# An order written out item by item for maxima, scores and background work, without the single dummy products of the opening

## The chip, the cores and the metric

The kernel runs on one core of a Trainium2 chip. The metric is device microseconds from one execution of the whole program; runs of one kernel mostly agree within 0.3%. TensorE (PE) multiplies, VectorE (DVE) and ScalarE (ACT) work on what it leaves in PSUM, GpSimd (POOL) works in SBUF only, and SyncE (SP) does nothing here but issue transfers. Each engine runs its own instructions strictly in the order in which they were written and waits on semaphores for the others.

## The reference

Two layers, each with cross-attention, self-attention and a mixture of experts, on x (4 batches x 128 tokens x 128 channels) with a context of 4 x 2048 x 128:

```python
x = x + xattn0(layernorm(x), ctx, ctx)          # 16 heads of 8 channels, 2048 keys, softmax
x = x + attn0(layernorm(x))                     # 128 tokens, rotary, window mask
x = x + ffn0(layernorm(x))                      # router: softmax, top 2 of 8 experts, and a shared one; gelu, 512 wide
x = x + xattn1(layernorm(x), ctx, ctx, mask)    # as xattn0, with a mask of keys per batch
x = x + attn1(layernorm(x))                     # one key head for all, causal
x = x + ffn1(layernorm(x))                      # top 2 of 8, and two shared; silu(gate) * up, 176 wide
```

Nearly all the work is in the two cross-attentions: 4 batches x 16 heads x 128 queries x 2048 keys in each layer.

## The kernel before

**One list for all engines.** A Python list `PLAN` holds some 1800 items, such as `("score", n, half, kt, bank)`. Every engine walks the same list and does its share of each item, so the list sets each engine's order, and an item that an engine has no share in does not concern it. `PLAN` is `OPENING + units(0) + MIDDLE + units(1) + ENDING`. `OPENING`, `MIDDLE` and `ENDING` are written out by hand. `units(layer)` makes eight units (4 batches n, counted on to 7 in layer 1, times 2 halves of 8 heads), and the dictionary `AFTER` hangs background items behind named steps of them.

**A unit.** For 16 tiles of 128 keys, `score` multiplies keys by queries into a 128x1024 PSUM tile in two banks (L754; in layer 1 the mask is added first by a product, L750), ACT takes the exponential (L1063), and `pv` multiplies by the values two or three tiles later (L765). Beside that the row maxima of the next unit are made: `max` is one product of 128 queries by 512 keys into one of three PSUM tiles (L698), reduced by DVE (L1348; L1350 with the mask in layer 1). 32 `max` make a unit's maxima; then `xmax` negates them on DVE, `xshift` turns them (PE L720) and writes them into rows of the query operand (DVE L1377), so that the scores come out shifted. The next unit's scores wait for this. Six `max` of each unit run a unit earlier (`AHEAD`).

**The three PSUM tiles** `pT0`, `pT1`, `pX` are a ring: every `max`, projection, turn and stack claims the next one and waits until the claim three earlier is emptied. The two tiles `pS` are a second ring for scores, and for the first-layer experts' `up0`.

**Keys.** A batch's keys are projected in four chunks (`key`, PE L659, ACT L1035 and L1036), split into three bf16 parts (`split`, on DVE L1326 to L1330 or on POOL L1634 to L1638), and stacked by 48 transfers of 64 KB that SP issues (L1719). ACT's `key(n, 0)` waits until all 48 transfers of the batch before have landed, because they read the buffer that it writes.

**The opening.** Before the first unit, its maxima are made as 16 `wide` pairs (two products of 512 columns, L711, reduced at once by DVE, L1363). Between them stand 20 `warm` items, each a dummy product into an idle PSUM tile (L654); `warm 10` and `warm 6` stand earlier. POOL fills rows of the key stack with a constant (`fill kst 0`, L1662) and issues the first load of the mask (`mload 0`, L1684).

**The middle.** The experts of layer 0 in two groups of batches: `up0` (PE L881, ACT gelu L1148), `down0` (PE L897, DVE L1506), the last two self-attentions in between, and at the seam to layer 1 the routing of the second group: `route` (logits on PE L862, a chain of some 20 small operations on DVE from L1457 to L1486 with one exponential by ACT), then `gt`, which turns the gates on PE (L871). Near it stand `mask 0 1` (DVE L1338, the second half of the mask of batch 4), `mload 2` (POOL, waits for `mask 0 1`), `key 5`, `split 5` (all on POOL) and `xstack 1` (queries of layer 1).

**Between units of the last batch and the middle** `take 3` copies the sums out of PSUM (ACT L1071), `stk` copies key stacks of the self-attention into `kst_a` (ACT L1110, DVE L1288), and `kst_a[1]` lies in the buffer `mbf` that holds probabilities until the last `pv`.

The order of `max` within a unit comes from a rule: after each bank's `score`, the next one of the step's list.

```python
        todo = [("max", *following[ahead - 1], h, kc) for ahead, h, kc in MAXS.get(kt, ()) if ahead <= len(following)]
        for bank in range(2):
            out.append(("score", n, half, kt, bank))
            out += todo[:1]
            todo = todo[1:]
```

## Time and profile before

| | |
|---|---|
| median of 3 runs | 799.16 us (797.99 to 799.59) |
| the profiled execution | 797.62 us, of which the span from first to last instruction is 795.8 us |
| mean granted clock of TensorE | 0.979 of full speed |
| busy: PE, DVE, ACT, POOL | 742.2, 593.5, 448.1, 105.9 us |
| PE without work over the span | 53.6 us |

The stages lie, in the profile, at 0 to 57 us (opening and the start of the first unit), to about 290 us (units of layer 0), to 424 us (the middle), to 702 us (units of layer 1) and to the end (the ending). A busy PE is not a PE at its peak, as the granted clock can be 1.2 instead of 2.4 GHz in a stretch: the clock has to be read beside the busy time. A row's wait names what came last by the profile.

### The profile page before, as it was taken

Reading aid. Unit: us, or ns where it says so; the run is one execution under the profiler, and the core shown is the slowest. Engines: PE = TensorE matmul, PEld = TensorE weight load, DVE = VectorE, ACT = ScalarE, POOL = GpSimd, SP = SyncE. Lnnn points to the kernel's source line nnn. Section 1 sums busy time; section 2 is a strip of 40 time slices with the busy share of each in tenths; the row PEclk is TensorE's granted clock in tenths of the full one; section 3 lists DMA queues with packets and bytes.
Section 4 is the critical chain, followed back from the end, with each engine's and each line's share of the span. In section 5 each row is a group of like instructions: output and inputs, shape, how many; then the busy total and the mean of one; then the engine's idle time right before and its main releaser. Section 6 shows DMA issues by size and latency. Waiting matters only on the chain.

```text
span 795.8 us, 20446 instructions
## 1 busy us (share of the span) xinstructions
PE 742.2 (93%) x8214; PEld 477.8 (60%) x8214; DVE 593.5 (75%) x1475; ACT 448.1 (56%) x633; POOL 105.9 (13%) x116
## 2 busy tenths in 40 slices
PE   7879999999999999985998999999999999988878
PEld 3235655765566866762874566566656666655656
DVE  7989888889989456546588976987798777466645
ACT  4337676676665775564443556655655646645332
POOL 2711011020100014115003000300121000110000
PEclk9989999999999999998998999999999999999979
DMA  7643504505460000460006400262054210000000
GB/s 266 128 88 59 97 9 75 88 2 87 75 242 10 2 12 2 73 134 27 1 3 103 108 2 2 47 124 46 1 107 82 99 41 2 2 1 1 1 8 8
DMA packets 17088, 45.05 MB, mean 57 GB/s; under 512 B 6923, under 2 KB 7819, under 8 KB 16139
## 3 DMA queue, kind: packets, MB, share of 16 engines
q1 hardware_dynamic: 14979, 35.59, 22.5%
q0 software_dynamic: 1152, 4.19, 1.9%
q10 hardware_dynamic: 864, 3.96, 1.3%
q8 instruction: 66, 1.08, 0.6%
q14 instruction: 27, 0.22, 0.1%
HBM read 18.30 MB, written 0.26 MB: 23 GB/s over the span
## 4 chain that ended last, share of the span: by engine, by line
PE 78%; DVE 12%; SPq 4%; issue 3%; ACT 2%; DMA 1%; POOL 0%; DVEq 0%; ACTq 0%; POOLq 0%
PE pO L765 15%; PE pS L754 13%; PE pT L698 8%; PE pS L750 7%; PE pX L698 4%; SPq L1719 4%; PE pS L881 4%; PE pT L897 3%; PE pT L686 2%; PE pT L659 2%; PE pS L914 2%; PE pT L728 2%; DVE mx L1348 1%; PE pT L925 1%; PE pX L686 1%
## 5 line engine op out<-in xcount | busy, mean ns | idle before, releaser
L1063 ACT ACTIVATE p_sb<-pS 128x1024 f32<-128x1024 f32 x136 | 137.5, 1023 | 105.5 <-PE pS L754 104.2
L754 PE MATMUL pS<-qst,big 128*128 128x256 bf16 x1024 | 194.0, 274 | 0.1
L754 PEld LDWEIGHTS pS<-qst,big 128*128 128x128 bf16 x1024 | 95.6, 98 | 89.7 <-issue 20.6
L1350 DVE CUSTOM_DVE_ANT_0 pT<-pT,mbf 128x512 f32<-128x512 f32 x167 | 115.0, 706 | 26.1 <-PE pT L698 24.4
L698 PE MATMUL pT<-big,qst 96*128 96x512 bf16 x318 | 123.3, 388 | 4.1 <-DVE qst L1377 1.4
L1348 DVE TENSOR_REDUCE mx<-pT 128x1 f32<-128x512 f32 x151 | 99.2, 684 | 13.4 <-PE pT L698 12.3
L750 PE MATMUL pS<-identb,mbf 128*128 128x512 bf16 x256 | 98.5, 385 | 0.1
L1063 ACT ACTIVATE ctx_sb<-pS 128x1024 f32<-128x1024 f32 x64 | 65.3, 1024 | 44.7 <-PE pS L754 44.6
L1063 ACT ACTIVATE mbf<-pS 128x1024 f32<-128x1024 f32 x64 | 63.8, 1023 | 25.5 <-PE pS L754 25.2
L1350 DVE CUSTOM_DVE_ANT_0 pX<-pX,mbf 128x512 f32<-128x512 f32 x89 | 62.8, 705 | 18.8 <-PE pX L698 18.4
L765 PE MATMUL pO<-p_sb,v_sb 128*9 128x128 f32 x2048 | 68.4, 273 | 0.0
L698 PE MATMUL pX<-big,qst 96*128 96x512 bf16 x162 | 63.0, 389 | 3.0 <-DVE mx L1348 1.9
L765 PEld LDWEIGHTS pO<-p_sb,v_sb 128*9 128x9 f32 x2048 | 49.7, 90 | 17.2 <-issue 15.5
L1348 DVE TENSOR_REDUCE mx<-pX 128x1 f32<-128x512 f32 x73 | 49.9, 683 | 5.5 <-PE pX L698 4.4
L1634 POOL TENSOR_TENSOR kf<-kf,kp 128x512 f32<-128x512 f32 x14 | 16.3, 1167 | 237.6 <-ACT kf L1036 237.3
L881 PE MATMUL pS<-xnt,big 128*128 128x256 f32 x144 | 41.7, 395 | 2.4 <-ACT p_sb L1063 1.4
L698 PEld LDWEIGHTS pT<-big,qst 96*128 96x128 bf16 x318 | 30.9, 97 | 18.0 <-DVE mx L1348 3.8
L1159 ACT ACTIVATE ctx_sb<-pS 88x256 f32<-88x256 f32 x40 | 15.0, 379 | 40.5 <-PE pS L914 35.8
L1350 DVE DVE_READ_ACCUMULATOR2_ANT mx<- 128x1 f32 x256 | 35.9, 140 | 0.1
L750 PEld LDWEIGHTS pS<-identb,mbf 128*128 128x128 bf16 x256 | 25.3, 99 | 16.5 <-issue 13.1
L765 PE MATMUL pO<-ctx_sb,v_sb 128*9 128x128 f32 x1024 | 34.8, 273 | 0.0
L765 PE MATMUL pO<-mbf,v_sb 128*9 128x128 f32 x1024 | 34.5, 273 | 0.0
(276 smaller groups left out, 1206.7 us busy)
## 6 DMA issues: line engine op xcount, KB each, us to landing
big<-kp SPq DMA_DIRECT2D x384, 64.0 KB, 2.4
mraw<-in_mask POOLq DMA_DIRECT2D x8, 512.0 KB, 5.1
ctx_sb<-in_ctxt ACTq DMA_DIRECT2D x3, 1024.0 KB, 7.4
big<-in_w1t SPq DMA_DIRECT2D x1, 2304.0 KB
big<-in_w2t SPq DMA_DIRECT2D x1, 2304.0 KB
big<-in_wgu SPq DMA_DIRECT2D x1, 1760.0 KB
ctx_sb<-in_ctxt SPq DMA_DIRECT2D x4, 256.0 KB, 6.0
big<-in_wd SPq DMA_DIRECT2D x1, 880.0 KB
```

The lines of the kernel that those rows point to most:

```text
L686: ins = mm_(tile[:, i * 128:(i + 1) * 128], ctx_sb[:, a:a + 128], wx("wv"), start=True, stop=True)
L698: mm_(tile[:, :], qst[0:SHIFT, b, p, h % 2, :], kst[kst_no(n, half)][0:SHIFT, pair, kc * 512:(kc + 1) * 512], start=True, stop=True).then_ ...
L750: mm_(o, mb[:, n % 2, k], identb[:, None, :].to_broadcast([128, 4, 128]), start=True, stop=False, skip_group_check=True)
L754: ins = mm_(o[:, i * 256:(i + 1) * 256], kst[kst_no(n, half)][:, p, k], qst[:, b, half * PU + p, :, :], start=(layer == 0), stop=True, ski ...
L765: ins = mm_(out[32 * j:32 * j + VW, (g0 + g) * 128:(g0 + g + 1) * 128], vt[:, 4 * (g0 + g) + j, :], p[:, i, (4 * g + j) * 128:(4 * g + j + ...
L881: mm_(tile[:, 0:256], w1_sb[:, ORDER0[i], k * 128:(k + 1) * 128], xnt[:, columns(FG[0][g])], start=True, stop=True)\
L897: ins = mm_(tile[:, j * 128:(j + 1) * 128], hid0[g][i % 2][:, k, j * T:(j + 1) * T], w2_sb[:, ORDER0[i] * C0 + k, :], start=(j == 0 and k ...
L1063: nc.scalar.activation(p[:, i, :], tile[:, :], ACT.Exp).then_inc(free, 1)
L1348: v.tensor_reduce(mx[:, h, kc:kc + 1], tile[:, :], AX.X, ALU.max).then_inc(free, 1)
L1350: v.tensor_tensor_reduce(tile[:, :], tile[:, :], mb[:, n % 2, kc * 512:(kc + 1) * 512], 1.0, -3e38, ALU.add, ALU.max, mx[:, h, kc:kc + 1]) ...
L1634: order.step(g.tensor_tensor(f, f, kp[:, 0, ks], ALU.subtract))
L1719: sp.dma_start(kst[kst_no(n, half)][i * SLOT:(i + 1) * SLOT, p - half * PU, :], kp[p * SLOT:(p + 1) * SLOT, part, :]).then_inc(kst_loaded[ ...
```

## The change

- `maxima()` gives the items `wide`, `max`, `xmax` and `xshift` in one sequence, the same as before. The lists hold a placeholder `N` where the next one of them stands, and `expand` fills the placeholders in. `steps(layer)` gives `score` and `pv` in the order of before, and `AFTER`, written anew, puts the placeholders and the background items behind them.
- The 20 single `warm` items are gone. `warm 10` and `warm 6` stay.
- `mload 0` moves ahead of `val 0`, and `fill kst 0` behind the first `wide`.
- At most places in the units the order of `max` against `score` comes out as before; where it differs, it is by one or two items, and by three at the start of layer 1.
- In the middle, `mask 0 1` moves behind `route 0 1`, `key 5 2` ahead of `xstack 1 0`, `split 5 0` ahead of `fill ones`, `mload 2` behind `down0 1 0 2`; `apply (f, 0, 1)` moves ahead by four items, and some 40 others by one to four.
- `stk 1 0` stands ahead of `take 3` now. Both engines that copy the stacks of this group wait for the last `pv` of layer 0 first.

```diff
+N = None
 AFTER = {
-    ('max', 0, 1, 1, 3): [('key', 1, 0)],
-    ('max', 0, 1, 2, 1): [('split', 1, 0), ('key', 1, 1)],
+    ('score', 0, 0, 0, 1): [N, N, ('key', 1, 0), N, N],
+    ('score', 0, 0, 1, 1): [N, ('split', 1, 0), ('key', 1, 1), ('split', 1, 1)],
+    ('score', 0, 0, 2, 0): [N],
...
-    ('pv', 3, 1, 14): [('take', 3), ('stk', 1, 0)],
+    ('pv', 3, 1, 12): [('stq', 1, 7), ('stk', 1, 0)],
...
+    ('score', 4, 0, 0, 0): [N, N],
+    ('score', 4, 0, 0, 1): [N],
+    ('score', 4, 0, 1, 0): [N],
...
 OPENING = [
-    ('key', 0, 3), ('loads',), ('split', 0, 0), ('split', 0, 1), ('split', 0, 2), ('picks',), ('split', 0, 3), ('xq', 0), ('val', 0, 0),
-    ('val', 0, 1), ('val', 0, 2), ('val', 0, 3), ('fill', 'kst', 0), ('mload', 0), ('warm', 6), ('xstack', 0, 0), ('xstack', 0, 1), ('xstack', 0, 2),
-    ('xstack', 0, 3), ('wide', 0, 0), ('xstack', 0, 4),  ('warm', 1), ('wide', 0, 1), ('warm', 1), 
...
-    ('warm', 1), ('wide', 7, 0), ('warm', 1),  ('wide', 7, 1),  ('xmax', 0, 0), ('xshift', 0, 0),
+    ('key', 0, 3), ('loads',), ('split', 0, 0), ('split', 0, 1), ('split', 0, 2), ('picks',), ('split', 0, 3), ('xq', 0), ('mload', 0),
+    ('val', 0, 0), ('val', 0, 1), ('val', 0, 2), ('val', 0, 3), ('warm', 6), ('xstack', 0, 0), ('xstack', 0, 1), ('xstack', 0, 2), ('xstack', 0, 3),
+    N, ('fill', 'kst', 0), ('xstack', 0, 4), N, ('xstack', 0, 5), N, N, ('xstack', 0, 6),
+    N, ('xstack', 0, 7), N, N, N, 
+    N, N, N, N, N, N,
+    N, N, N, N, N, N, N, N, N, N,
...
 MIDDLE = [
-    ('xturn', 3), ('up0', 0, 0, 0), ('gt', 0), ('up0', 0, 0, 1), ('xback', 3), ('up0', 0, 0, 2), ('stk', 1, 1), ('up0', 0, 0, 3), ('stk', 1, 2),
+    ('take', 3), ('xturn', 3), ('up0', 0, 0, 0), ('up0', 0, 0, 1), ('stk', 1, 1), ('gt', 0), ('xback', 3), ('up0', 0, 0, 2), ('up0', 0, 0, 3),
...
-    ('turn', ('x', 1)), ('key', 5, 0), ('xq', 1), ('key', 5, 1), ('mask', 0, 1), ('fill', 'ones', 0), ('route', 0, 1), ('split', 5, 0),
-    ('xstack', 1, 0), ('xstack', 1, 1), ('key', 5, 2), ('gt', 1), ('split', 5, 1), ('key', 5, 3), ('mload', 2), ('xstack', 1, 2), ('xstack', 1, 3),
-    ('down0', 1, 0, 2), ('down0', 1, 0, 3), ('up0', 1, 1, 2), ('up0', 1, 1, 3), ('max', 4, 0, 0, 0), ('up0', 1, 2, 0), ('up0', 1, 2, 1),
+    ('apply', ('x', 1)), ('turn', ('x', 1)), ('key', 5, 0), ('xq', 1), ('key', 5, 1), ('split', 5, 0), ('route', 0, 1), ('key', 5, 2),
+    ('fill', 'ones', 0), ('mask', 0, 1), ('xstack', 1, 0), ('xstack', 1, 1), ('split', 5, 1), ('gt', 1), ('key', 5, 3), ('down0', 1, 0, 2),
+    ('xstack', 1, 2), ('mload', 2), ('xstack', 1, 3), ('down0', 1, 0, 3), ('up0', 1, 1, 2), ('up0', 1, 1, 3), N, N, ('up0', 1, 2, 0),
...
+def maxima():
+
+    yield from (("wide", h, j) for h in range(HU) for j in range(2))
+    yield from (("xmax", 0, 0), ("xshift", 0, 0))
...
+def steps(layer):
+
     out = []
...
+            out += [("score", layer * B + u // 2, u % 2, kt, bank) for bank in range(2)]
+            if kt % 2:
+                done = [divmod(u * KT + kt - back, KT) for back in (3, 2)]
+                out += [("pv", layer * B + v // 2, v % 2, k) for v, k in done if v >= 0]
...
+def expand(items):
+    following = maxima()
+    return [next(following) if item is N else item for item in items]
+
+
+PLAN = expand(OPENING + steps(0) + MIDDLE + steps(1) + ENDING)
...
                 if turn % 3 == 0:
                     for q in range(NP):
                         act.wait_ge(kst_loaded[q], 16 * NKD * B * (turn // 3 + 1))
+                elif turn == 1:
+                    act.wait_ge(*weighed(("x", LAST, 1, KT - 1)))
...
+                elif turn == 1:
+                    dve.wait_ge(*weighed(("x", LAST, 1, KT - 1)))
```

## Rows read from the trace of the kernel before

**Rows 1.** The page: each engine's busy time, share of the span and instructions.

```profile
PE 742.2 (93%) x8214; PEld 477.8 (60%) x8214; DVE 593.5 (75%) x1475; ACT 448.1 (56%) x633; POOL 105.9 (13%) x116
```

**Rows 2.** Stretches: length; PE, PEld, DVE, ACT, POOL busy; clock; DMA share; GB/s.

```profile
360.00:380.00 20.00, 10.38 (x54) 5.85 (x53) 13.12 (x30) 8.98 (x16) 12.83 (x13) 0.83 0.09 27
...
540.00:560.00 20.00, 20.00 (x259) 13.55 (x258) 13.71 (x40) 10.76 (x13) 0.00 (x0) 1.00 0.18 31
```

**Rows 3.** Waits of PE: who waited for whom, us in total, times, longest.

```profile
PE pT L871 <- DVE gates L1486: 7.5, 1, 7.5
```

**Rows 4.** Timeline of the opening: start, length, engine, instruction, idle before and releaser.

```profile
12.42 1.64 DVE L1326 TENSOR_TENSOR p_sb<-p_sb,kp 128x512 f32<-128x512 f32 x1
...
18.12 32.18 SPq L1719 DMA_DIRECT2D big<-kp  x48
...
25.29 18.19 DVE L1363 TENSOR_REDUCE mx<-pS 128x1 f32<-128x1024 f32 x16
...
26.81 0.61 PE L711 MATMUL pS<-big,qst 96*128 96x512 bf16 x2
...
35.24 0.73 POOL L1684 DMA_DIRECT2D mraw<-in_mask  x1 [0.31 <-POOL big L1662]
...
53.62 1.10 PE L659 MATMUL pT<-ctx_sb,ws_x 128*128 128x512 f32 x2 [0.63 <-ACT kf L1036]
```

**Rows 5.** Stretches of 1 us in the opening, columns as in rows 2.

```profile
38.00:39.00 1.00, 0.88 (x3) 0.16 (x3) 1.00 (x2) 0.00 (x0) 0.00 (x0) 1.00 1.00 401
...
43.00:44.00 1.00, 0.00 (x0) 0.00 (x0) 0.48 (x1) 0.00 (x0) 0.00 (x0) 1.00 0.56 94
...
45.00:46.00 1.00, 0.91 (x2) 0.00 (x1) 1.00 (x1) 0.00 (x0) 0.00 (x0) 0.50 0.74 123
...
51.00:52.00 1.00, 1.00 (x3) 0.20 (x2) 0.35 (x1) 0.26 (x1) 0.00 (x0) 0.62 0.79 135
```

**Rows 6.** Timeline around the second routing.

```profile
362.89 1.64 DVE L1338 TENSOR_SCALAR mbf<-mraw 128x1024 bf16<-128x1024 int32 x1
...
364.45 0.16 DVE L1457 TENSOR_REDUCE r1c<-pT 128x2 f32<-128x16 f32 x1
...
365.56 0.17 DVE L1453 TENSOR_TENSOR kf<-kf,r1c 128x16 f32<-128x16 f32 x1
...
366.69 0.81 DVE L1453 TENSOR_TENSOR kf<-kf,r1c 128x16 f32<-128x16 f32 x1
...
367.76 0.59 POOL L1684 DMA_DIRECT2D mraw<-in_mask  x1 [0.30 <-POOL kp L1638]
367.95 1.64 DVE L1453 TENSOR_TENSOR kf<-kf,r1c 128x16 f32<-128x16 f32 x1
368.38 1.16 POOL L1634 TENSOR_TENSOR p_sb<-p_sb,kp 128x512 f32<-128x512 f32 x1
...
369.62 0.63 DVE L1474 SCALAR_TENSOR_TENSOR kf<-kf,cst 128x16 f32<-128x16 f32 x1
...
370.49 0.99 DVE L1453 TENSOR_TENSOR kf<-kf,r1c 128x16 f32<-128x16 f32 x1
...
372.19 1.01 PE L871 MATMUL pT<-cst,gates 128*9 128x128 f32 x4 [7.45 <-DVE gates L1486]
```

**Rows 7.** Stretches of 1 us at the second routing.

```profile
369.00:370.00 1.00, 0.00 (x0) 0.00 (x0) 0.96 (x2) 0.00 (x0) 0.94 (x2) 0.60 0.86 139
...
376.00:377.00 1.00, 1.00 (x9) 0.90 (x8) 0.67 (x2) 1.00 (x3) 0.34 (x1) 0.99 0.00 0
```

**Rows 8.** Timeline at the start of layer 1's units.

```profile
421.81 0.61 PE L698 MATMUL pT<-big,qst 96*128 96x512 bf16 x1 [0.45 <-DVE mx L1350]
```

**Rows 9.** Timeline at three small seams.

```profile
186.05 0.39 PE L698 MATMUL pT<-big,qst 96*128 96x512 bf16 x1 [0.96 <-DMA big<-kp]
...
289.95 0.26 ACT L1110 CAST mbf<-pX 96x128 bf16<-96x128 f32 x1
...
351.88 0.49 PE L642 MATMUL pX<-cst,xn 128*128 128x128 f32 x2 [0.31 <-DVE xn L1233]
```

More of the change, by code:

```diff
@@ new lines @@
+    ('score', 5, 0, 1, 0): [N],
+    ('score', 5, 0, 1, 1): [N],
+    ('score', 5, 0, 2, 0): [N],
+    ('score', 5, 0, 2, 1): [N, ('take', 4), ('split', 6, 0), ('key', 6, 1)],
+    ('score', 5, 0, 3, 0): [N],
+    ('score', 5, 0, 3, 1): [N],
+    ('pv', 5, 0, 1): [('split', 6, 1), ('xturn', 4)],
+    ('score', 5, 0, 4, 0): [N],
+    ('score', 5, 0, 4, 1): [N, ('key', 6, 2)],
+    ('score', 5, 0, 5, 0): [N],
+    ('score', 5, 0, 5, 1): [N],
+    ('pv', 5, 0, 3): [('split', 6, 2), ('key', 6, 3)],
@@ L377 @@
+    ('up0', 1, 7, 0), N, ('up0', 1, 7, 1), N, ('down0', 1, 6, 2), N, ('down0', 1, 6, 3), ('up0', 1, 7, 2), N, ('up0', 1, 7, 3), N, N,
+    ('up0', 1, 8, 0), ('fill', 'kst', 1), N, ('up0', 1, 8, 1), N, ('down0', 1, 7, 2), N, ('down0', 1, 7, 3), N, ('up0', 1, 8, 2), ('up0', 1, 8, 3),
+    N, N, ('exp table',), ('down0', 1, 8, 2), N, ('down0', 1, 8, 3), N, N, N, N, N, N, N,
 ]
```

629 lines of the change are left out of this document (466 added, 163 removed), and 27 rows, old and new, of tables (ENDING, MIDDLE).

## The prediction

> **What bounds the kernel now.** I read the page first. TensorE is busy in 742.2 of 795.8 us [rows 1], so 53.6 us are all that any order can win, short of a faster clock. The table of stretches says where they are not: in the units of layer 1 PE is busy in 20.00 of 20 us at full clock [rows 2], and a list that puts the same instructions in another order there wins nothing. In the middle PE works 10.38 of 20 us, at a mean clock of 0.83 [rows 2]. The waits of PE name the reason, the longest single one of the kernel: 7.5 us for `gates` [rows 3]. The timeline shows the work behind that wait, a chain of small operations on DVE from 364.45 us on [rows 6]. The opening is the other place: DVE reduces 16 wide pairs in 18.19 us, 1.14 each, while SP takes 32.18 us to issue the 48 stack transfers of batch 0 [rows 4]. PE then waits 0.63 us for ACT's `key 1 0` at 53.62 [rows 4], and that wait is the end of SP's chain: whatever starts the 48 issues later moves this point by as much, and whatever delays the maxima by less than 0.63 us moves nothing.
>
> **What the change does not touch.** I counted both lists item by item. No product, reduction or exponential is added or removed but the 20 single dummies. In the units the maxima stand against the scores as before, or one or two places off, with three at the start of layer 1. So for the 280 us of layer 1's units [rows 2] and for most of layer 0's I put nothing. The ending's items keep their order on each engine but for exchanges that no engine sees: nothing.
>
> **The opening.** A dummy product is half of a pair of 0.61 us [rows 4], some 0.3 us, and all 20 are 6 us of PE. They lie beside DVE: a pair takes PE 0.61 us and DVE 1.14 us, so taking them out frees PE only to wait. Gain 0. What they might have held up is the clock. The clock was at 0.50 at 45 to 46 us, after a stretch in which PE had nothing to do, and was full again within 51 to 52 [rows 5]: it fell even with the dummies there. I take this to stay so: 0. At half clock throughout, a pair would take PE up to 1.22 us, 0.08 above DVE's 1.14, or 1.3 us over 16 pairs, of which 0.63 are hidden: upper bound 0.7, beside what a clock that returns late would cost (a rival below).
>
> `mload 0` goes from 35.24 us to just behind `xq 0`, to about 13.6 us (an estimate from the neighbours in the list). There DVE makes the splits (1.64 us at 12.42) after which SP can begin its issues at 18.12 [rows 4]. On POOL only `fill kst 0` stood before it and now stands behind; its rows are wanted by the first scores, far later. Two costs are possible. First, DVE may stand while POOL issues, 0.73 us [rows 4]: between 0 and 0.73. Second, its 512 KB, which at the 401 GB/s of 38 to 39 us [rows 5] take 1.3 us, may come ahead of the context or the first stack transfers: between 0 and 1.3. On the other side, the DMA is free of it at 38 us, but SP's issues pace the stacks there: gain 0. I take +0.6 (0 to +2.0), most of the first, as the row that follows lies nearest.
>
> At 367.95 an operation of DVE with two inputs in SBUF, 16 elements wide, took 1.64 us; the same line took 0.17 at 365.56 [rows 6]. It began while POOL issued a transfer (367.76 to 368.35) and ended only with POOL's next operation, at 369.54. The Trainium skill ("SBUF — State Buffer", "Who interferes with whom") has it that such operations of VectorE and GpSimd's reads share one port pair and lock each other out, and that writing descriptors goes by the other side of it. By that rule the issue alone does not hold DVE, and the opening term would be +0.1 and the whole 0.5 us less; the row, which stood 0.43 us before POOL's operation had even begun, speaks rather for a hold by the issue too.
>
> **The second routing.** This is the main term. Before: mask (1.64 us on DVE, from 362.89), chain from 364.45, PE released at 372.19 [rows 6]. After, `mask 0 1` stands behind the route, so the chain starts about 1.55 us earlier, at 362.9. That alone is not worth 1.55. Four of its operations are overlong, 0.81, 1.64, 0.63 and 0.99 us instead of 0.17, each ending with an operation of POOL's splits [rows 6]. The split that runs from 364.06 to 367.47 is there in both lists, and I let the chain run against it: its operations at about 364.1 and 365.8 are held in turn, and the one that took 0.81 ends at 367.50 again. The early start is eaten by the split. But then POOL's next item is `mload 2`, which waits for `mask 0 1`, now behind the chain; so the issue at 367.76 and the split from 368.38 on move behind the chain, and the last three overlong operations become short: 1.47 + 0.46 + 0.82 = 2.75 us. The gates are ready at about 369.4, PE resumes at 369.5 instead of 372.19: −2.7. Ends: 0, if POOL's split runs on as before; −4.9, if nothing holds the chain (3.4 of overlong time and 1.5 of start).
>
> What is late next: the mask, 1.64 us, now sits ahead of DVE's emptying of `xstack 1 0`, which ended at 372.95 before and would end at 369.4 + 1.64 + 0.87, at 371.9. The third claim of the ring behind it, `down0 1 0 2`, needs that tile; PE comes there after `gt` and `key 5 3` at about 372.6, so this costs nothing, or 0.8 us if PE is at full clock. POOL's `split 5 2` is 3 us late; its transfers are wanted only by layer 1's second batch.
>
> The clock: the granted clock fell within 369 to 370, after PE had stood since 364.7, and was full again at 376 [rows 7], 3.8 us after PE resumed. After, PE stands from about 363.7 to 369.5, so I expect it to fall again, and to return as long after the start of work as before: 0. If it returns at 376 as before, 2.7 us more are worked at half: +1.4. If it doesn't fall, the half of 3.8 comes back: −1.9.
>
> **Small places.** At the start of layer 1 three maxima fewer stand ahead of the first score; PE waited 0.45 us for DVE there [rows 8]: −0.4 (0 to −0.5). `apply (f, 0, 1)` stands four items earlier, and PE's wait of 0.31 at 351.88 [rows 9] can go: −0.3 (0 to −0.3). `stk 1 0` now stands ahead of `take 3`, so ACT copies a stack, 0.26 us [rows 9], before the sums that the turn waits for: +0.2 (0 to +0.3). At 186.05 a maximum waits 0.96 us for the stacks' transfers [rows 9], and it now stands ahead of a score that covered part of that: +0.4 (0 to +0.6).
>
> **The sum.** +0.6 − 2.7 + 0 − 0.4 − 0.3 + 0.2 + 0.4 = −2.2 us, on the profiled execution's 797.62 us (a span of 795.8 and 1.8 around it): 795.4. That execution lies 1.54 below the median of the runs, 799.16, which is the level to forecast: 797.0.
>
> **The rivals.** *The clock stays up at the gates.* With PE idle 1.75 us less, 5.8 instead of 7.5, the clock might not fall: 797.0 − 1.9 = 795.1, and down to 793.5 if the chain is also freer than I let it be. Against it: the fall came some 4.5 us into the idle time. Chance 0.15.
>
> *The gain is given back.* The list only permits the early gates; if POOL's split still runs beside the chain's tail (its items may not wait as I read them), the −2.7 goes, and what is left is about zero: 799.2. The same end is reached if the clock returns at 376 whatever PE does (+1.4) and the mask's 0.8 us comes to bear: 797.0 + 2.2 = 799.2. For it: half of the 7.45 us is bound by things that the change does not take away. Chance 0.23.
>
> *Slower: the opening without dummies.* If single products between the pairs were what let the clock be full at 51.76, it stays at 1.2 GHz longer. PE is busy all through 51 to 52 [rows 5], so each us at half costs 0.5. One more stretch as long as the one from 44.94 to 51.76, 6.8 us, costs 3.4, and the slow pairs 0.7: 799.16 − 2.2 + 4.1 = 801.1. It decides from 7.6 us of extra half clock on, or 6.2 with the pairs' 0.7. For it: PE is busy 0.88 of 38 to 39 with dummies, and without them some 0.54 of the time (0.61 of 1.14). Against it: the clock fell with the dummies too, after idle time that they did not fill (PE did nothing in 43 to 44 [rows 5]). Chance 0.20. The Trainium skill ("TensorE: Matmul & The Clock Gate", "What's actually happening") calls the throttled state the default, which activity releases; by that rule dropping the dummies tends to this rival.
>
> **The numbers.** A measurement here tells from no change what exceeds about 0.2%, 1.6 us: faster is below 797.6, slower above 800.8. The forecast has a chance of 0.42 and a range of its own of 795.5 to 798.6, seven tenths of it on the faster side. Faster: 0.29 + 0.15 = 0.44. Same: 0.13 of the forecast, 0.21 of the given-back case and 0.02 of the slower one, 0.36. Slower: 0.18 + 0.02 = 0.20. The range runs from 793.5, where the free chain and the full clock meet, to 801.5, just past the slower case.
>
> **What would show it.** Right: PE's wait for `gates` falls from 7.5 to about 5.7 us and ends near 369.5 less what the opening lost; in the chain one or two operations are overlong, not four, and POOL is idle beside its last 2 us. The 16 wide pairs still take 18.2 us; SP's issues start 0 to 0.7 us later; the clock is at half from about 45 to 52. Wrong: SP's first issue moves by more than 1 us, the clock in 52 to 58 is 0.50, the clock at the gates stays full, or the units of layer 1 take another time than before.

## The result: 7.6 us faster, where 1.4 to 2.2 were forecast

The changed kernel takes 790.83 us in the median of six runs (789.45 to 792.01), against 798.42 us for the kernel before in six runs (797.74 to 799.59). The ratio is 0.9901, with a 95% interval of 0.9888 to 0.9915. The direction was forecast, the size was not: 797.0 us was predicted (2.2 below the 799.16 that it started from, 1.4 below the 798.42 measured here), and 793.5 was the lower end of the range. The profiled execution takes 789.45 us, 8.17 less than that of before, and its span is 787.6 us, 8.2 less.

The two traces are best compared by landmarks that both have. DVE's last step of a unit's maxima (`mneg`), ACT's `take` and the end of the routing chain stand once per unit, and the difference of their starts, the drift, shows where the gain came: a negative change is time won. This table is worked out from the two timelines (time before, time after minus before):

| landmark | before, us | drift, us | change of it in the stretch ending there |
|---|---|---|---|
| `mneg` of the opening | 44.42 | +0.35 | +0.35 |
| `mneg` of layer 0's sixth unit | 186.77 | +0.76 | +0.41 |
| `take 3`, end of layer 0's units | 289.47 | −0.27 | −1.03 |
| first `key 5` on ACT, ahead of the routing | 359.30 | −1.17 | −0.90 |
| end of the routing chain | 371.87 | −4.81 | −3.64 |
| `mneg` of layer 1's first unit | 418.89 | −4.80 | +0.01 |
| `mneg` of the next | 451.18 | −6.63 | −1.83 |
| `take 7`, end of layer 1's units | 701.25 | −7.96 | −1.33 |
| end of the span | 795.8 | −8.2 | −0.2 |

The page of after shows that PE's busy time fell by 5.8 us, from the 742.2 of [rows 1]. Only 1.9 of it lie in the opening, where the 20 dummies are gone (34.45 to 32.59 us up to `mneg`; of this PE works 7.59 us at half clock, against 3.29 before). The rest is the same products in less busy time.

```profile
PE 736.4 (94%) x8194; PEld 477.1 (61%) x8194; DVE 590.1 (75%) x1475; ACT 448.0 (57%) x633; POOL 106.6 (14%) x116
```

**The second routing.** The waits of PE have the answer to [rows 3]: 4.9 us instead of 7.5.

```profile
PE pT L1203 <- DVE gates L1822: 4.9, 1, 4.9
```

The timeline of after around it, to be held against [rows 6] (start, length, engine, instruction):

```profile
361.73 0.16 DVE L1793 TENSOR_REDUCE r1c<-pT 128x2 f32<-128x16 f32 x1
...
362.85 0.17 DVE L1789 TENSOR_TENSOR kf<-kf,r1c 128x16 f32<-128x16 f32 x1
...
363.52 1.15 POOL L1970 TENSOR_TENSOR p_sb<-p_sb,kp 128x512 f32<-128x512 f32 x1
...
363.88 0.82 DVE L1789 TENSOR_TENSOR kf<-kf,r1c 128x16 f32<-128x16 f32 x1
...
365.16 0.27 DVE L1789 TENSOR_TENSOR kf<-kf,r1c 128x16 f32<-128x16 f32 x1
...
365.87 0.81 DVE L1789 TENSOR_TENSOR kf<-kf,r1c 128x16 f32<-128x16 f32 x1
...
367.27 0.69 DVE L1674 TENSOR_SCALAR mbf<-mraw 128x1024 bf16<-128x1024 int32 x1
367.39 1.01 PE L1203 MATMUL pT<-cst,gates 128*9 128x128 f32 x4 [4.86 <-DVE gates L1822]
...
368.52 0.59 POOL L2020 DMA_DIRECT2D mraw<-in_mask  x1 [1.88 <-DVE mbf L1674]
```

The chain runs from 361.73 to 367.24, 5.5 us instead of the 7.6 from 364.45 to 372.05. POOL's `mload 2` now stands at 368.52, behind the mask, and nothing of POOL's runs between 366.65 and there. Two operations are still long at 0.8 us, each until POOL's operation beside it ends. The clock fell here as it had before [rows 7]; it came back in the second of these two microseconds, that is after PE had worked again since 367.39 (columns as in [rows 2]).

```profile
364.00:365.00 1.00, 0.00 (x0) 0.00 (x0) 0.93 (x3) 0.28 (x1) 0.94 (x2) 0.94 0.00 0
...
371.00:372.00 1.00, 1.00 (x7) 0.88 (x5) 0.00 (x0) 0.71 (x2) 0.94 (x1) 0.65 0.66 270
```

**The opening.** In the timeline of after, for [rows 4]:

```profile
14.49 0.73 POOL L2020 DMA_DIRECT2D mraw<-in_mask  x1 [0.31 <-POOL kp L1974]
14.50 0.69 DVE L1666 TENSOR_TENSOR kp<-p_sb,kp 128x512 bf16<-128x512 f32 x1
...
17.27 0.69 DVE L1666 TENSOR_TENSOR kp<-p_sb,kp 128x512 bf16<-128x512 f32 x1
...
18.05 31.32 SPq L2055 DMA_DIRECT2D big<-kp  x48
...
25.29 18.55 DVE L1699 TENSOR_REDUCE mx<-pS 128x1 f32<-128x1024 f32 x16 [0.82 <-PE pS L1043]
...
36.84 1.03 PE L1043 MATMUL pS<-big,qst 96*128 96x512 bf16 x2 [0.19 <-DVE mx L1699]
```

SP begins as early as before and is done 0.9 us sooner. A pair takes PE 1.03 us at half clock, still less than DVE's 1.16, and the 16 maxima take 0.36 us more. The clock stands at half from about 33.8 to 54.3 us instead of from 44.9 to 51.8 [rows 5]; these are stretches of 2 us, in the first the fall and in the last the return:

```profile
32.00:34.00 2.00, 1.16 (x4) 0.24 (x4) 2.00 (x3) 0.00 (x0) 2.00 (x1) 0.95 0.61 103
34.00:36.00 2.00, 1.57 (x4) 0.26 (x4) 2.00 (x3) 0.00 (x0) 0.81 (x1) 0.50 0.61 107
...
54.00:56.00 2.00, 2.00 (x12) 1.11 (x10) 1.78 (x3) 1.53 (x3) 0.00 (x0) 0.93 0.00 0
```

### The profile page after: what moved, and what is told of

It is laid out like the page before. It is cut to its first block, busy times and chain, and to the rows that moved or that the text cites. A ratio compares the mean times of both kernels' runs of the same rounds, so it can differ in the third digit from the quotient of the medians.

```text
span 787.6 us, 20415 instructions
## 1 busy us (share of the span) xinstructions
PE 736.4 (94%) x8194; PEld 477.1 (61%) x8194; DVE 590.1 (75%) x1475; ACT 448.0 (57%) x633; POOL 106.6 (14%) x116
## 4 chain that ended last, share of the span: by engine, by line
PE 75%; DVE 17%; issue 3%; ACT 2%; DMA 1%; SPq 0%; POOL 0%; DVEq 0%; ACTq 0%; POOLq 0%
PE pO L1097 14%; PE pS L1086 13%; PE pT L1030 8%; PE pS L1082 7%; PE pX L1030 4%; DVE mx L1684 4%; PE pT L1229 3%; PE pS L1213 3%; PE pT L1018 3%; DVE mx L1699 2%; PE pT L991 2%; PE pS L1246 2%; PE pX L991 1%; PE pT L1060 1%; DVE qst L1713 1%
## 5 line engine op out<-in xcount | busy, mean ns | idle before, releaser
L1086 PE MATMUL pS<-qst,big 128*128 128x256 bf16 x1024 | 191.2, 274 | 0.1
```

The lines of the kernel that those rows point to most:

```text
L1086: ins = mm_(o[:, i * 256:(i + 1) * 256], kst[kst_no(n, half)][:, p, k], qst[:, b, half * PU + p, :, :], start=(layer == 0), stop=True, ski ...
```

## The experiments

Most take the list of one of the two kernels and put a part of the other's in its place. Each time is the median of 4 to 12 runs; a ratio of 0.001 is 0.8 us.

**The second routing alone.** Before, with the changed list from `key 5 0` to the next experts (mask behind the route, `key 5 2` ahead of `xstack 1 0`, `fill ones` between two splits, `mload 2` behind `down0 1 0 2`).

```diff
-('mask', 0, 1), ('fill', 'ones', 0), ('route', 0, 1), ('split', 5, 0), ('xstack', 1, 0), ('xstack', 1, 1), ('key', 5, 2),
-('gt', 1), ('split', 5, 1), ('key', 5, 3), ('mload', 2), ...
+('split', 5, 0), ('route', 0, 1), ('key', 5, 2), ('fill', 'ones', 0), ('mask', 0, 1), ('xstack', 1, 0), ('xstack', 1, 1),
+('split', 5, 1), ('gt', 1), ('key', 5, 3), ('down0', 1, 0, 2), ('xstack', 1, 2), ('mload', 2), ...
```

> The kernel before, with the changed list for the stretch around the second routing alone (from stats of batch group 1's gates to the first four chunks of layer 1's maxima: mask 0 1 behind the route, fill ones between split 5 0 and split 5 1, mload 2 later, key 5 2 earlier). Theory: the gates come early because POOL no longer runs beside the tail of DVE's chain; PE's wait for them falls from 7.45 to about 4.9 us and the kernel gains 3.6 us, about 794.8 against 798.4. Rival: the gain there depends on what the other stretches shift (the phase of the clock), and alone the stretch gives 2.5 us or less.

Measured: 794.44 against 798.27 us, ratio 0.9954 (0.9937 to 0.9970), so −3.7 us (−2.4 to −5.0). In its trace the wait for the gates is 4.9 us, and from `take 3` to the end of the chain it gains 3.73 us. The theory holds; this is nearly half of the whole gain.

**The mask alone.** Before, with `mask 0 1` behind the route and nothing else: the case whose working the prediction gives.

```diff
-('mask', 0, 1), ('fill', 'ones', 0), ('route', 0, 1), ('split', 5, 0),
+('fill', 'ones', 0), ('route', 0, 1), ('mask', 0, 1), ('split', 5, 0),
```

> The kernel before, with mask 0 1 alone moved behind the route (nothing else of the change; fill ones stays ahead of split 5 0). Theory: this is the case that the prediction worked out; the chain starts 1.5 us earlier and runs against split 5 1, while mload 2 and split 5 2 wait for the mask; gates 2.7 us earlier and the kernel 2.7 us faster, 795.6. Rival: the mask alone is the whole gain of the stretch, as split 5 1 holds the chain no longer than in the changed kernel: 3.7 us, 794.6. A second rival: the earlier gates meet a half clock that lasts as long as before, 1.3 us or less.

Measured: 794.80 against 797.69 us, ratio 0.9961 (0.9946 to 0.9975), −3.1 us (−2.0 to −4.3). The interval holds 2.7 as well as 3.7. The trace speaks for the first rival: from `take 3` to the end of the chain it gains 3.56 us, where the whole changed stretch gains 3.73, and the chain takes 5.5 us, as in the changed kernel. It also shows why the working came out too small. The first two-input operation of the chain that POOL could hold ends before POOL starts:

```profile
363.49 0.16 DVE L1461 TENSOR_REDUCE r1c<-pT 128x2 f32<-128x16 f32 x1
...
364.61 0.17 DVE L1457 TENSOR_TENSOR kf<-kf,r1c 128x16 f32<-128x16 f32 x1
364.66 1.15 POOL L1638 TENSOR_TENSOR p_sb<-p_sb,kp 128x512 f32<-128x512 f32 x1
...
365.02 0.83 DVE L1457 TENSOR_TENSOR kf<-kf,r1c 128x16 f32<-128x16 f32 x1
...
368.83 0.17 DVE L1490 TENSOR_TENSOR gates<-kf 128x16 f32<-128x16 f32 x1
```

The one at 364.61 begins 0.05 us ahead of POOL's first operation and takes 0.17 us; the prediction had it begin as that operation did and wait for its end, over a microsecond. Up to the end of the chain the rest of the changed stretch adds no more than 0.2 us to the mask's part.

**POOL kept free of the chain.** The changed kernel, with `mload 2` (which waits for the mask) and `fill ones` ahead of `split 5 1`, so that POOL stands through the chain.

```diff
-('key', 5, 2), ('fill', 'ones', 0), ('mask', 0, 1), ('xstack', 1, 0), ('xstack', 1, 1), ('split', 5, 1), ('gt', 1),
-... ('xstack', 1, 2), ('mload', 2), ('xstack', 1, 3),
+('key', 5, 2), ('mask', 0, 1), ('xstack', 1, 0), ('xstack', 1, 1), ('mload', 2), ('fill', 'ones', 0), ('split', 5, 1), ('gt', 1),
+... ('xstack', 1, 2), ('xstack', 1, 3),
```

> The changed kernel, with mload 2 (which waits for mask 0 1, behind the chain) and fill ones put ahead of split 5 1 on POOL, so that POOL does nothing beside the chain after split 5 0. Theory: the three operations still overlong in the changed kernel (0.82, 0.27, 0.81 us instead of 0.17) become short, the gates come 1.4 us earlier and the kernel is 1.4 us faster, 789.4 against 790.8. Rival: the overlong operations are not POOL's doing, or PE meets the mask, which now ends later than the gates' use, or split 5 1 to 5 3 come late for the stacks: 790.8 or slower.

Measured: 792.23 against 797.69 us, ratio 0.9914 (0.9891 to 0.9938), with runs from 788.66 to 794.38. The time does not tell it from the changed kernel. The trace does what the theory says of the chain: from `take 3` to the end of the chain it gains 5.9 us where the changed kernel gains 4.5. But this execution had lost 2.5 us by its first units and did not gain at the start of layer 1 (below). With the old opening the same edit was measured again; that is the last experiment.

**The start of layer 1 alone.** Before, with the changed list from the end of the middle to the seventh score of the first unit: three maxima fewer ahead of the first score.

```diff
-... ('max', 4, 1, 0, 2), ('max', 4, 1, 0, 3), ('max', 4, 1, 1, 0), ('max', 4, 1, 1, 1), ('score', 4, 0, 0, 0),
-('max', 4, 1, 1, 2), ('score', 4, 0, 0, 1), ('max', 4, 1, 1, 3), ('score', 4, 0, 1, 0), ...
+... ('max', 4, 1, 0, 2), ('score', 4, 0, 0, 0), ('max', 4, 1, 0, 3), ('max', 4, 1, 1, 0), ('score', 4, 0, 0, 1),
+('max', 4, 1, 1, 1), ('score', 4, 0, 1, 0), ('max', 4, 1, 1, 2), ...
```

> The kernel before, with the changed list for the start of layer 1's first unit alone (three maxima fewer ahead of the first score). Theory: the earlier score fills PE where it waited for DVE, and the half clock that follows ends sooner (it lasted from 420.4 to 427.2 us before and from 415 to 418.6 after): 1.8 us gained, 796.6 against 798.4. Rival: the order alone is worth the 0.4 us of the wait removed, and the shorter half clock came from the 4.8 us by which everything ahead had shifted: 798.0.

Measured: 796.29 against 798.27 us, ratio 0.9976 (0.9962 to 0.9990), −1.9 us (−0.8 to −3.0), and 1.84 us in the trace between the same two landmarks as above. The theory holds: nothing ahead of this place was changed here. And in the trace of the second routing alone this place comes 4.0 us earlier with its old order, the half clock lasts 6.8 us as before, and nothing is gained (+0.05), so the shift is not the cause. The stretches show what happens. First the kernel before:

```profile
420.00:422.00 2.00, 0.80 (x2) 0.21 (x2) 1.72 (x4) 0.00 (x0) 1.13 (x1) 0.60 0.63 105
422.00:424.00 2.00, 1.90 (x5) 0.51 (x5) 2.00 (x7) 0.00 (x0) 2.00 (x1) 0.50 0.65 107
424.00:426.00 2.00, 2.00 (x8) 1.01 (x7) 1.77 (x6) 0.10 (x1) 2.00 (x1) 0.50 0.62 107
426.00:428.00 2.00, 2.00 (x10) 1.03 (x9) 1.25 (x3) 0.98 (x2) 1.78 (x1) 0.69 0.62 102
```

Then the changed kernel:

```profile
416.00:418.00 2.00, 2.00 (x6) 0.67 (x7) 1.84 (x5) 0.00 (x0) 1.94 (x1) 0.52 0.72 115
418.00:420.00 2.00, 2.00 (x9) 1.05 (x8) 1.96 (x7) 0.83 (x1) 2.00 (x1) 0.63 0.59 102
420.00:422.00 2.00, 2.00 (x14) 1.13 (x12) 2.00 (x7) 1.22 (x2) 2.00 (x1) 1.00 0.61 100
```

The third number from the end is the clock. Before, PE has two products in 420 to 422, and the clock is at half from about 420.4 to 427.2. After, PE has work all through from 416 on, and the clock is full again at about 419.5. Some 3.4 us less at half are 1.7 us, nearly the whole gain. It is not certain in each execution. The old start has the long half clock in all eight traces that have it, the new one in three of twelve. The changed kernel itself, in another execution:

```profile
416.00:418.00 2.00, 1.43 (x5) 0.44 (x5) 1.72 (x6) 0.00 (x0) 1.57 (x1) 0.76 0.61 103
418.00:420.00 2.00, 1.97 (x6) 0.89 (x7) 1.96 (x7) 0.47 (x1) 2.00 (x1) 0.50 0.59 98
420.00:422.00 2.00, 2.00 (x8) 1.05 (x7) 1.48 (x4) 0.56 (x1) 2.00 (x1) 0.50 0.67 109
422.00:424.00 2.00, 2.00 (x8) 0.83 (x7) 0.96 (x3) 1.02 (x1) 1.34 (x1) 0.53 0.59 98
```

There the half clock lasts from about 417.0 to 423.9, and the landmarks show no gain at this place (+0.03 instead of −1.83).

**Both together.** Before, with the changed list from the second routing to the start of layer 1: the two diffs above, and the experts between them, where single maxima change places with an `up0` or a `down0`.

> The kernel before, with the changed list from the second routing to the first scores of layer 1 (the two parts measured alone at -3.7 and -1.9, and the stretch of experts between them). Theory: they add up, -5.6 us, a ratio of 0.993. Rival: the two share one gain, as the start of layer 1 gains only by where the clock's fall comes to lie after the shift: -3.7, a ratio of 0.9954. A second rival: the experts between them add what is missing, a ratio of 0.991 or less.

Measured: 791.39 against 797.81 us, ratio 0.9930 (0.9908 to 0.9951), −5.6 us (−3.9 to −7.3): the two add up. In its trace they gain 3.72 and 1.81 us, and the experts between them lose 0.05.

**The units of layer 0 alone.** Before, with all items between the first score of layer 0 and its last one in the changed order; one place of many, the one with the row at 186.05 [rows 9]:

```diff
-('score', 2, 0, 13, 0), ('max', 3, 0, 0, 0), ('score', 2, 0, 13, 1), ('max', 3, 0, 0, 1), ('pv', 2, 0, 10), ('pv', 2, 0, 11),
+('max', 3, 0, 0, 0), ('score', 2, 0, 13, 0), ('score', 2, 0, 13, 1), ('pv', 2, 0, 10), ('pv', 2, 0, 11), ('max', 3, 0, 0, 1),
...
```

> The kernel before, with the changed list for the eight units of layer 0 alone. Theory: the traces of before and after drift apart by 0.6 to 1.3 us between 190 and 290 us, at single seams where a maximum or a transfer was late: 797.4 against 798.4. Rival: a steady unit can win nothing from another order, and the drift is what the shifted opening or the single execution made of it: within 0.3 us of 798.4.

Measured: 798.74 against 798.27 us, ratio 0.9998 (0.9987 to 1.0009). No gain by the time. The traces say that there is one, and that it is lost in other executions. Between the landmarks at 186.77 and 289.47 us, six of the eleven traces that have the new list gain 0.5 to 1.0 us, one nothing, and four lose 0.3 to 1.1. Those four are this kernel and three others, and in each the clock fell to half at about 192 us, after PE's waits between 188 and 191; in none of the nine traces with the old list did it fall there. From this experiment:

```profile
190.00:192.00 2.00, 0.73 (x4) 0.37 (x3) 1.86 (x5) 0.78 (x2) 0.00 (x0) 1.00 0.67 107
192.00:194.00 2.00, 1.98 (x35) 1.35 (x36) 1.85 (x3) 1.02 (x1) 0.00 (x0) 0.77 0.70 115
194.00:196.00 2.00, 2.00 (x15) 1.07 (x7) 1.23 (x3) 0.14 (x1) 0.00 (x0) 0.50 0.25 41
```

**The units of layer 1 alone,** from the middle of the first one to the last score; one place of many:

```diff
-('score', 6, 0, 7, 0), ('max', 6, 1, 5, 0), ('score', 6, 0, 7, 1), ('xback', 5), ('split', 7, 3), ('mask', 3, 0), ('max', 6, 1, 5, 1),
+('score', 6, 0, 7, 0), ('xback', 5), ('split', 7, 3), ('mask', 3, 0), ('max', 6, 1, 5, 0), ('score', 6, 0, 7, 1), ('max', 6, 1, 5, 1),
...
```

> The kernel before, with the changed list for the units of layer 1 alone, from the middle of their first unit on. Theory: the traces drift apart by 1.3 us between 451 and 701 us, in portions of 0.1 to 0.3 us at the places where PE goes from one kind of product to another or meets a turn; this list alone brings it: 797.1 against 798.4. Rival: a stretch in which PE is busy in 20.00 of 20 us wins nothing by order, and the drift was of that one pair of executions: within 0.3 us of 798.4.

Measured: 797.27 against 797.69 us, ratio 0.9993 (0.9984 to 1.0002), −0.6 us (−1.3 to +0.2), which alone tells nothing from no change. Its trace gains 1.54 us between the landmarks at 451.18 and 701.25, and each of the changed kernel's own traces 1.3 to 1.5. Behind `take 7` it loses 0.72 again, as the clock is at half there for 13.7 us instead of 10.2, and its span of 795.2 us is 0.6 below the 795.8 of before, which is what the time shows. PE has hardly any idle time in these units in either kernel; here from `take` to `take`, before and then after:

```profile
564.39:637.17 72.78, 72.46 (x866) 44.62 (x865) 61.13 (x174) 43.45 (x54) 9.79 (x13) 1.00 0.37 79
637.17:701.25 64.08, 63.79 (x919) 42.53 (x917) 41.84 (x126) 38.84 (x50) 2.72 (x6) 1.00 0.06 14
```

```profile
557.49:629.86 72.37, 72.21 (x866) 44.43 (x865) 61.40 (x174) 43.51 (x55) 9.95 (x13) 1.00 0.37 80
629.86:693.29 63.43, 63.22 (x919) 42.53 (x917) 41.81 (x126) 38.91 (x50) 2.73 (x6) 1.00 0.05 13
```

The same 866 and 919 products take 0.41 and 0.65 us less. This is the list's doing and not the execution's: all eleven traces with the new list gain 0.41 or 0.42 and 0.64 in these two stretches, and the eight others with the old one are within 0.01 of before. The idle time makes up only 0.16 and 0.08 us of the gain. The rest lies in the spacing of products that the profile counts as busy. Summed by the kind of product, from its start to the next one's, no kind gains more than 0.3 us. What makes the single spacings shorter was not settled.

**The opening's list alone** (no single dummies, `mload 0` behind `xq 0`, `fill kst 0` behind the first `wide`), in the kernel before; the next two diffs together are its edit.

> The kernel before, with the changed list for the opening alone (no single dummies, mload 0 earlier, fill kst 0 behind the first wide pair). Theory: PE at half clock from about 34 to 54.6 us instead of 45 to 51.8, but paced by DVE's maxima; SP's stack issues, 31.3 instead of 32.2 us, take away the wait at 53.6; 0.4 to 0.8 us slower, 799.0. Rival: the dummies cost something that the trace hides, and without them it is 0.5 us or more faster. A second rival: the clock returns much later in some executions, over 2 us slower.

Measured: 800.34 against 797.69 us, ratio 1.0033 (1.0021 to 1.0045): 2.6 us slower. That is more than the theory has and as much as its second rival, but not for the rival's reason: in its trace the clock is full again at 53.9 us, no later than the theory says. So it was taken apart.

**The kernel before without the 20 single dummies:**

```diff
-... ('warm', 1), ('wide', 0, 1), ('warm', 1), ('xstack', 0, 5), ('wide', 1, 0), ('warm', 1), ...
+... ('wide', 0, 1), ('xstack', 0, 5), ('wide', 1, 0), ...
```

> The kernel before without the 20 single dummies, and nothing else. Theory: the dummies kept the clock up between the wide pairs; without them it is at 1.2 GHz from the first third of the maxima to the first scores, and this alone is the 2 to 2.6 us that the opening's list cost: a ratio of 1.003. Rival: the maxima are paced by DVE at either clock, and the loss came from mload 0 and fill kst 0: a ratio of 1.000.

Measured: 799.83 against 798.16 us, ratio 1.0022 (1.0008 to 1.0035), +1.7 us.

**The kernel before with the two POOL items moved,** dummies kept:

```diff
-('xq', 0), ('val', 0, 0), ..., ('val', 0, 3), ('fill', 'kst', 0), ('mload', 0), ('warm', 6), ..., ('wide', 0, 0), ('xstack', 0, 4),
+('xq', 0), ('mload', 0), ('val', 0, 0), ..., ('val', 0, 3), ('warm', 6), ..., ('wide', 0, 0), ('fill', 'kst', 0), ('xstack', 0, 4),
```

> The kernel before with mload 0 behind xq 0 and fill kst 0 behind the first wide pair, dummies kept. Theory (dummies are the loss): 0 to 0.9 us faster, as SP's 48 issues take 31.3 instead of 32.2 us once POOL's load no longer runs beside them, and the wait of 0.63 at 53.6 goes: a ratio of 0.999 to 1.000. Rival (these two are the loss): 2 us slower, a ratio of 1.003.

Measured: 798.15 against 798.16 us, ratio 1.0005 (0.9992 to 1.0017). The loss comes with the dummies' absence: 1.7 us alone, whose interval (0.6 to 2.8) holds the 2.6 as well. Without them the clock falls some 11 us earlier; first the kernel without them, then the one with only POOL's items moved:

```profile
32.00:34.00 2.00, 1.39 (x4) 0.21 (x4) 2.00 (x2) 0.00 (x0) 2.00 (x1) 0.82 0.60 98
34.00:36.00 2.00, 1.71 (x5) 0.26 (x4) 1.99 (x3) 0.00 (x0) 1.69 (x2) 0.50 0.42 74
...
52.00:54.00 2.00, 2.00 (x7) 0.78 (x6) 0.55 (x1) 1.39 (x3) 0.00 (x0) 0.56 0.45 152
```

```profile
34.00:36.00 2.00, 1.86 (x8) 0.40 (x7) 2.00 (x3) 0.00 (x0) 0.90 (x1) 1.00 0.70 113
...
44.00:46.00 2.00, 1.09 (x3) 0.23 (x3) 1.29 (x4) 0.00 (x0) 0.00 (x0) 0.55 0.62 105
...
52.00:54.00 2.00, 1.43 (x7) 0.61 (x6) 1.63 (x3) 2.00 (x3) 0.00 (x0) 1.00 0.43 145
```

At 73.68 us, the `mneg` of the second unit, the first trails by 0.87 us and the second leads by 0.30. The half clock while DVE paces the maxima is nearly free; what costs in the opening is its last part, from about 51.0 to 53.8 us, when the first scores keep PE busy. That is about half of what this trace loses (1.6 us). Another 0.70 us goes between 371.87 and 451.18: around the gates, where nothing was changed, the clock is at half from 364.4 to 378.0 us, 13.7 us instead of 6.8 [rows 7]. Two of its stretches:

```profile
364.00:366.00 2.00, 1.93 (x10) 0.86 (x10) 1.79 (x3) 0.24 (x2) 1.92 (x2) 0.59 0.00 0
...
376.00:378.00 2.00, 2.00 (x13) 1.32 (x13) 0.87 (x2) 1.75 (x4) 0.34 (x1) 0.50 0.00 0
```

The trace of the opening's list alone has the same long half clock there (0.57 us lost), but so has that of the start of layer 1 alone, which keeps the dummies. That this half of the loss is the dummies' doing is not shown.

**The changed kernel with the dummies put back** (its other changes in the opening kept). The list of this run has `warm 10` twice as well, which its expectation does not name:

```diff
-('warm', 10), ('key', 0, 0), ...
+('warm', 10), ('warm', 10), ('key', 0, 0), ...
-... ('wide', 0, 1), ('xstack', 0, 5), ('wide', 1, 0), ('wide', 1, 1), ...
+... ('warm', 1), ('wide', 0, 1), ('xstack', 0, 5), ('warm', 1), ('wide', 1, 0), ('warm', 1), ('wide', 1, 1), ...
```

> The changed kernel, with the 20 single dummy products put back between the wide pairs. Theory: DVE's 16 wide maxima set the pace there, so the dummies are worth only what the clock does: with them it stays at full speed up to about 45 us and is back at 51.8 instead of 54.6, and the first unit comes 0.4 to 0.8 us sooner: 790.2 against 790.8 for the changed kernel. Rival: the dummies held PE and ACT up at the seam to the first scores, and putting them back costs 0.5 us or more.

Measured: 792.39 against 798.27 us, ratio 0.9914 (0.9898 to 0.9930), not told from the changed kernel. About the single dummies this says nothing, as the ten more at the start hold PE up. The first projection begins at 7.41 us instead of 5.73, and the opening's `mneg` comes 1.1 us later than in the changed kernel. The row of these dummies, first in the changed kernel and then here:

```profile
0.89 4.43 PE L986 MATMUL pX<-mhalf 128*8 128x512 bf16 x10 [0.89 <-POOL mhalf L2022]
```

```profile
0.89 6.60 PE L996 MATMUL pX<-mhalf 128*8 128x512 bf16 x20 [0.89 <-POOL mhalf L2032]
```

**The changed kernel with the whole old opening, and the changed kernel again,** on one chip; the edit is that of the two diffs above, the other way round:

> The changed kernel with the opening's list of the kernel before (the 20 single dummies, fill kst 0 and mload 0 in their old places). The opening's new list alone made the kernel before 2.6 us slower (ratio 1.0033, 1.0021 to 1.0045). Theory: that loss is in the changed kernel too, and its old opening makes it 2 to 2.6 us faster than the changed kernel, a ratio of 0.987 to the kernel before. Rival: the loss of the opening depends on how the half clock falls later, and in the changed kernel the opening costs what its trace shows, 0.4 to 0.8 us: a ratio of 0.989.

> The changed kernel again, beside the others on the same chip: a ratio of 0.990 to the kernel before. If the parts add up (the second routing -3.7, the start of layer 1 -1.9, the units of layer 1 -0.6, the units of layer 0 0, the opening +2.6), they make -3.6 us, and another 4 us lie in the first part of the middle or in how the parts meet.

Measured: 789.23 against 798.16 us with the old opening, ratio 0.9895 (0.9880 to 0.9910); the changed kernel 791.94, ratio 0.9925 (0.9901 to 0.9949). Measured once more side by side, later:

> The changed kernel with the old opening, again, now beside the two others on one chip. Theory: 1.5 to 2.4 us faster than the changed kernel, a ratio of about 0.989. Rival: the first measurement of the pair (0.9895 and 0.9925) was drawn apart by slow executions of the changed kernel, and the two are within 0.8 us.

> The changed kernel as control beside the two: a ratio of 0.990 to 0.9925 to the kernel before, as in its two measurements so far.

Measured: 790.41 (ratio 0.9909, 0.9887 to 0.9930) and 791.63 (0.9916, 0.9890 to 0.9942) against 798.82 us. Each time the old opening is ahead, by 2.7 and by 1.2 us, but the intervals overlap; over all their runs the medians are 790.32 us (eleven) and 791.06 (eighteen). Inside the changed kernel the loss is likely and not shown.

**The first part of the middle undone** in the changed kernel, from the end of layer 0's units to the second routing; one place of many:

```diff
-('down0', 0, 1, 1), ('stk', 1, 7), ('av', 2), ('up0', 0, 2, 2), ('swapk', 2),
+('down0', 0, 1, 1), ('up0', 0, 2, 2), ('stk', 1, 7), ('av', 2), ('swapk', 2),
...
```

> The changed kernel, with the list of the kernel before for the first part of the middle (from the end of layer 0's units to the second routing). Theory: three executions of the changed list all gain 0.9 us between 289 and 359 us, at several small seams of the experts and the last self-attentions; undoing this costs 0.9 us: a ratio of 0.992 where the changed kernel has 0.990 to 0.9925. Rival: this part is the missing gain of some 3 us (the parts measured alone make about -4 of -7.9): a ratio of 0.994 or more.

Measured: 791.37 against 797.81 us, ratio 0.9916 (0.9899 to 0.9932), which the time does not tell from the changed kernel. From `take 3` to the end of the chain this trace gains 3.88 us where the six traces that have the changed list there gain 4.53 to 4.55, so this part is worth about 0.7 us. It is not the missing gain. The parts' times add up to some −4.3 us (opening +2.6, this part −0.7 by its trace, second routing −3.7, start of layer 1 −1.9, its units −0.6), and the changed kernel has −7.6, −6.0 and −6.7 in its three measurements: 1.7 to 3.3 us stay without an account. A part of it may be clock: the trace of the opening's list alone also loses 0.57 us at the gates and 0.58 behind `take 7`, which the changed kernel's first trace does not.

**The best of it:** the changed kernel with the old opening and with POOL kept free of the chain (the diffs of both stand above).

> The changed kernel with the old opening (single dummies, which gained 2.4 us beside it) and with mload 2 and fill ones ahead of split 5 1 (which brought the gates 1.4 us earlier in its trace). Theory: both add up, a ratio of 0.988 to the kernel before, 1.3 us below the changed kernel with the old opening. Rival: what the gates gain is lost to the half clock behind it: a ratio of 0.9895.

> The changed kernel with the old opening and with POOL kept free of DVE's chain, again. Theory: 1.3 us faster than with the old opening alone (ratio 0.9875), as its trace has the chain at 4.1 instead of 5.5 us, unless the half clock at 192 us that its first profile showed falls in most executions. Rival: no faster than with the old opening alone, because what the gates gain is waited for at the next seam.

Measured: 790.74 against 797.81 us, ratio 0.9907 (0.9891 to 0.9923), and again 789.71 against 798.82 us, ratio 0.9886 (0.9870 to 0.9901). The second had the changed kernel (0.9916) beside it. The chain is now free from end to end, in the first of the two traces:

```profile
364.35 0.17 DVE L1803 TENSOR_TENSOR kf<-kf,r1c 128x16 f32<-128x16 f32 x1
...
364.97 0.17 DVE L1803 TENSOR_TENSOR kf<-kf,r1c 128x16 f32<-128x16 f32 x1
...
366.21 0.18 DVE L1803 TENSOR_TENSOR kf<-kf,r1c 128x16 f32<-128x16 f32 x1
...
367.10 1.01 PE L1217 MATMUL pT<-cst,gates 128*9 128x128 f32 x4 [3.48 <-DVE gates L1836]
```

It takes 4.1 us instead of 5.5. Up to 419 us the two traces lose 0.58 and 0.24 us again; but the trace with the old opening alone, whose chain takes 5.5 us, loses 0.62 there too, so this is not the price of the free chain. Both profiled executions of this kernel had the half clock at 192 us. Over nine runs its median is 790.06 us, against 790.32 over eleven with the old opening alone and 791.06 over eighteen of the changed kernel. That the free chain makes the kernel faster is not shown.

## Why the prediction was wrong in size

Held against the table of landmarks, by the terms of the prediction's sum:

| term | predicted | in the trace | by its own experiment |
|---|---|---|---|
| opening | +0.6 | +0.8 | +2.6 alone, 0.7 to 2.7 in the changed kernel (not settled) |
| maximum at 186 us, and the units of layer 0 | +0.4 | −1.0 | 0, as a fall of the clock takes it back in some executions |
| small places of the middle | −0.1 | −0.9 | about −0.7 by the trace |
| second routing | −2.7 | −3.6 | −3.7 |
| clock at the gates | 0 | 0.0 | |
| start of layer 1 | −0.4 | −1.8 | −1.9 |
| units of layer 1 | 0 | −1.3 | −0.6, −1.5 in its trace |
| ending | 0 | −0.2 | |
| sum | −2.2 | −8.0 (span −8.2) | |

**The second routing: right in its mechanism, one operation off.** The waiting `mload 2` and the freed tail of the chain are as worked out, and the chain starts 1.55 us earlier, as put. What was mis-sized is the part that runs against `split 5 1`: the chain takes 5.5 us where 6.5 was worked out. Three holds were put there, the first as long as POOL's first operation, and in the run of the mask alone this one misses POOL by 0.05 us. In the changed list the split comes later still, as `fill ones` stands ahead of it. The mask behind the chain took 0.69 us instead of 1.64, as POOL now stands beside it; this was not foreseen and cost nothing either way. POOL is idle beside the chain's last 0.6 us, where its last 2 were put.

**The clock at the gates: right.** It fell, was at half for 6.8 us as before, and PE worked 4.3 us before it returned, against 3.8. From the end of the chain to 419 us the drift doesn't change in this execution. That it comes to nothing so exactly is luck: in five other traces with the same gates it changes by −0.33 to +0.62 us.

**The start of layer 1: the term that failed most plainly.** The prediction priced the 0.45 us wait of [rows 8] and stopped there. The product in that row is itself evidence: 0.61 us where the same product takes 0.39 in [rows 9]. PE was at half clock there, and the order of maxima and scores decides how soon it has enough work to leave it. In the three traces in which the half clock stays long with the new order, the gain is nil (+0.01 to +0.03), so even the 0.4 us for the wait alone was not there to be had. The prediction weighed the clock at two places, and the trace of before has this third one as well (the first stretches under "The start of layer 1 alone").

**The units: the argument was too strong.** "Busy in 20.00 of 20 us" was read as a bound. But the profile's busy time includes what products wait under each other's modelled ends, so 866 equal products could still be 0.41 us shorter together. That the order wins nothing where PE is hardly ever idle is refuted by the traces; the time alone can't decide it, with −0.6 us (−1.3 to +0.2). In layer 0 the term for the maximum at 186.05 had the wrong sign too: it did not wait longer for the transfers, and in the changed kernel PE waits 0.32 us ahead of it, for DVE, instead of 0.96 for the transfers.

**The opening: the number near the trace's by luck, the reason wrong.** `mload 0` cost nothing: SP began at 18.05 instead of 18.12, and the run with POOL's two items moved has 798.15 against 798.16 us. The 0.73 us came from the row at 367.95 [rows 6], taken as a hold by POOL's issue. In the changed kernel POOL's issue at 14.49 and a two-input operation of DVE at 14.50 run side by side, and the latter takes 0.69 us, the length that it has alone at 17.27. The Trainium skill ("SBUF — State Buffer", "Who interferes with whom") says that it is GpSimd's reads that such an operation contends with; the rows at 14.49 agree with it against the prediction's reading. Why the operation at 367.95, which needs 0.17 us, was not through in the 0.43 us before POOL's own began stays unexplained; all seven traces with the old list have it at 1.64 or 1.65 us. What did cost was the dummies' absence: the clock did not "stay so", for which the prediction put 0, but fell 11 us earlier and came back 2.5 us later. The slower rival had this, at too high a price: 2.5 to 2.7 us more of half clock at the first scores instead of 6.8, and 1.7 us alone, not 4.1.

**The rivals.** That the gain is given back is refuted at the gates and holds in some executions only, in layer 0's units and behind `take 7`. The clock that stays up at the gates did not happen. None of them had what came, several places each worth a microsecond in the same direction, and so the range ended 2.7 us above the median. Two of the prediction's own signs of being wrong came: the units of layer 1 took another time, and the clock was at half in a part of 52 to 58 us.

## What to carry to other kernels

A chain of tiny two-input DVE operations that PE waits for is worth clearing of POOL's work beside it: several were stretched from 0.17 to 0.8 us and more, and here moving one DVE item behind the chain, for which POOL's next item waits, brought some 3 us without a new semaphore. What freeing the whole chain brings beyond that shows in the traces alone, as 1.4 us. At every place where PE stands, look up the granted clock for the microseconds that follow it: what fills PE first may be worth more than the wait that it removes. A busy share of 1.00 is no proof that order has nothing left to win.
